# Path weights mixed without transposes, a rounded identity, and other banks for one batch's token tiles

## What was changed

The path weights are now stored with input features on the partitions, as the stage needs them, so TensorE does not transpose them. `mod` then varies along a row: its 16x128 column block is transposed once by TensorE (after step 5 of the first layer), copied out by ScalarE, written to a buffer in memory, and read back as rows on all partitions. GpSimd multiplies one half of each path tile by its row, VectorE the other half, and VectorE adds them; before, ScalarE and VectorE scaled by a column. The path stage's tiles are read from `path_t` in SBUF and no longer from banks 6 and 7. The identity added in the fold's last step is a rounded (fp32r) copy. The third batch's first token tile moves from bank 4 to bank 2, the three others to banks 0, 1 and 2.

```diff
+        mod_row = fold[:, 0:L, :]
...
-                return bank[6 + k % 2][:, :]
+                return path_t[:, k, :]
...
-        LATE_BANK = {1: 2, 2: 0, 3: 1}
-        LAST_SLICE = {1: 5, 2: 6, 3: 7}
+        LATE_BANK = {0: 2, 1: 0, 2: 1, 3: 2}
+        LAST_SLICE = {0: 5, 1: 6, 2: 7}
...
                 if g == 2 * RING:
+                    sp.wait_ge(mod_turned, 1)
+                    sp.dma_start(mod_pool, mod_t[:, :]).then_inc(rows_out, 16)
+                if g == FT - 2:
+
+                    sp.wait_ge(llo, KT)
+                    sp.wait_ge(rows_out, 16)
+                    sp.dma_start(mod_row, mod_pool.rearrange("(l c) p -> l (c p)", l=L).partition_broadcast(P)).then_inc(
+                        rows_in, 16)
...
+            nc.gpsimd.tensor_tensor(ident_r[:, :], ident[:, :], ident[:, :], ALU.mult).then_inc(const_done, 1)
...
+            pool.wait_ge(rows_in, 16)
             for l in range(L):
                 for j in range(KT):
+                    g = at["P", l, j]
+                    pool.wait_ge(raw_in[g % RING], raw_value(g))
+                    first = raw_slot[g % RING][:, 0:D]
+                    nc.gpsimd.tensor_tensor(first, first, mod_row[:, l, 0:D], ALU.mult).then_inc(path_scaled, 1)
                     pool.wait_ge(path_mixed, l * KT + j + 1)
...
-            def path_scale(l, j):
...
+            def mod_turn():
+
+                act.wait_ge(mod_mm, 1)
+                nc.scalar.activation(mod_t[:, :], bank[1][0:2 * L * KT, 0:P], ACT.Copy).then_inc(mod_turned, 1)
...
                 ent_split(0, k)
+                if k == MOD_STEP + 1:
+                    mod_turn()
...
+                dve.wait_ge(raw_in[g % RING], raw_value(g))
+                dve.wait_ge(rows_in, 16)
+                own.inc(nc.vector.tensor_tensor(second, second, mod_row[:, l, D:2 * D], ALU.mult), dve)
                 dve.wait_ge(path_scaled, l * KT + j + 1)
...
-                nc.vector.scalar_tensor_tensor(path_t[:, j, :], slot[:, D:2 * D], trig_col[:, 0, c:c + 1],
-                                               slot[:, 0:D], ALU.mult, ALU.add).then_inc(path_mixed, 1)
+                if l:
+                    dve.wait_ge(stage_done, KT + j + 1)
+                nc.vector.tensor_tensor(path_t[:, j, :], second, slot[:, 0:D], ALU.add).then_inc(path_mixed, 1)
...
-                        nc.tensor.matmul(bank[first_bank + m][:, s], ident[:, :], ident[:, :], start=False,
+                        nc.tensor.matmul(bank[first_bank + m][:, s], ident_r[:, :], ident_r[:, :], start=False,
                                          stop=False)
...
-            def path_turn(n):
...
             for k in range(FT):
                 ent_step(0, k)
+                if k == MOD_STEP:
+                    pe.wait_ge(mod_done, 1)
+                    pe.wait_ge(q_lo, 2)
+                    nc.tensor.transpose(bank[1][0:2 * L * KT, 0:P], trig_col[:, 0, :], ident[:, :]).then_inc(mod_mm, 1)
...
-                if k in PATH_STEP:
-                    path_turn(PATH_STEP[k])
```

More of the change, by code:

```diff
@@ L97, in build @@
         ident = sb("ident", [P, P])
+        ident_r = sb("ident_r", [P, P], F32R)
         mb_h = sb("mb_h", [P, KT, 2 * D], F32R)
@@ L114, in build @@
         ones = sb("ones", [P, P])
+        mod_t = sb("mod_t", [2 * L * KT, P])
         trig_col = sb("trig_col", [P, 3, 2 * L * KT])
@@ L156, in build @@
         am_h, am_l = late_l[:, 0, :], late_l[:, 1, :]
+        mod_pool = nc.dram_tensor("mod_pool", (L * 2 * KT, P), F32, kind="Internal").ap()
         q_pool = nc.dram_tensor("q_pool", (NADAPT, 2, RANK, 2 * D), F32, kind="Internal").ap()
@@ L188, in build @@
         path_ready = sem("path_ready")
-        path_mm = sem("path_mm")
+        rows_out = sem("rows_out")
+        rows_in = sem("rows_in")
         hi_done = sem("hi_done")
@@ L203, in build @@
         mod_done = sem("mod_done")
+        mod_mm = sem("mod_mm")
+        mod_turned = sem("mod_turned")
         summed = sem("summed")
@@ L292, in build @@
         P_STEP = 11
+        MOD_STEP = 5
         SLICE_STEP = {1: 0, 2: 1, 3: 2, 5: 3, 6: 4, 8: 5, 9: 6, 10: 7}
@@ L326, in x_source @@
             return amp if bb < 2 else path_t
-        LATE_BANK = {1: 2, 2: 0, 3: 1}
-        LAST_SLICE = {1: 5, 2: 6, 3: 7}
+        LATE_BANK = {0: 2, 1: 0, 2: 1, 3: 2}
+        LAST_SLICE = {0: 5, 1: 6, 2: 7}
         def is_late(b, st, i):
-            return b == B - 2 and st == STAGES - 1 and i in LATE_BANK
+            return (b, st) == (B - 2, STAGES - 1) and i > 0
         def late_after(st):
@@ L348, in y_bank @@
         def y_bank(b, st, i):
-            return LATE_BANK[i] if is_late(b, st, i) else Y_BANK + i
+            return LATE_BANK[i] if (b, st) == (B - 2, STAGES - 1) else Y_BANK + i
         def used_before(b, st, i):
@@ L426, in _ @@
                 if g == 2 * RING:
+                    sp.wait_ge(mod_turned, 1)
[5 more added lines that the diff above has]
+                        rows_in, 16)
+                if g == 2 * RING:
                     sp.wait_ge(const_done, 5)
@@ L432, in batch @@
                 if b + 2 < B:
-                    sp.wait_ge(path_mm, 2 * KT)
+                    sp.wait_ge(stage_done, 3 * KT)
                     sp.wait_ge(xlo, (b + 2) * KT)
@@ L585, in stage_sum @@
                 if st % 2:
-                    act.wait_ge(path_mm, u - KT + 1)
+                    act.wait_ge(path_ready, (st // 2) * KT + k + 1)
                 elif k == 0:
@@ L699, in _ @@
                 if k < FT:
-                    for l in range(L):
-                        if k in PATH_LOAD[l]:
-                            path_scale(l, PATH_LOAD[l].index(k))
                     ent_split(1, k)
@@ L926, in path_mix @@
                 g = at["P", l, j]
-                c = (2 * l + 1) * KT + j
                 slot = raw_slot[g % RING]
+                second = slot[:, D:2 * D]
+                dve.wait_ge(raw_in[g % RING], raw_value(g))
+                dve.wait_ge(rows_in, 16)
+                own.inc(nc.vector.tensor_tensor(second, second, mod_row[:, l, D:2 * D], ALU.mult), dve)
                 dve.wait_ge(path_scaled, l * KT + j + 1)
-                if j == 0:
-                    if l:
-                        dve.wait_ge(path_mm, KT)
-                nc.vector.scalar_tensor_tensor(path_t[:, j, :], slot[:, D:2 * D], trig_col[:, 0, c:c + 1],
-                                               slot[:, 0:D], ALU.mult, ALU.add).then_inc(path_mixed, 1)
+                if l:
+                    dve.wait_ge(stage_done, KT + j + 1)
+                nc.vector.tensor_tensor(path_t[:, j, :], second, slot[:, 0:D], ALU.add).then_inc(path_mixed, 1)
             def stage_tile(st, k):
@@ L1330, in p_product @@
                 last.then_inc(p_mm, 1)
-            def path_turn(n):
[L1334 to L1341, removed]
+            pe.wait_ge(const_done, 7)
             pe.wait_ge(m_act, KT)
@@ L1408, in stage_product @@
                 before = used_before(b, st, i)
-                if is_late(b, st, i):
+                if (b, st) == (B - 2, STAGES - 1) and i in LAST_SLICE:
                     pe.wait_ge(s_act, (B - 1) * NSLICE + LAST_SLICE[i] + 1)
                 elif before is None:
-                    if i >= 2:
-                        pe.wait_ge(stage_done, 2 * KT + 1 + i)
+                    pass
                 elif before[1] == 0:
@@ L1520 @@
         "ent": np.concatenate([f("ent_w").transpose(0, 2, 1), f("ent_pw")], axis=2).reshape(L, FT, P, 2 * D),
-        "path": f("path_w").transpose(0, 1, 3, 2).reshape(L, 2, KT, P, D).transpose(0, 2, 3, 1, 4).reshape(L, KT, P, 2 * D),
+        "path": f("path_w").reshape(L, 2, KT, P, D).transpose(0, 2, 3, 1, 4).reshape(L, KT, P, 2 * D),
     }
```

## The program it belongs to

```python
c = x @ W.T + ((x @ A[idx].T) @ Bm[idx].T) * scalings[idx]
amp = sigmoid(c @ amp_w + amp_b)
ph = tanh(c @ ph_w + ph_b) * pi
h = (cos(ph) + sin(ph)) * amp
for l in range(2):
    ent = (h @ ent_w[l] + ent_b[l]) @ ent_pw[l] + ent_pb[l]     # 512 -> 2048 -> 512
    h = layer_norm(h + ent, ln3_g[l], ln3_b[l])
    mod = cos(phase[l]) + sin(phase[l])                          # 2 x 512, over output features
    t = einsum('bsd,pdf->pbsf', h, path_w[l]) + path_b[l]
    h = layer_norm(h + sum(t * mod[:, None, None, :], axis=0), ln4_g[l], ln4_b[l])
out = x + h
```

## Where the time went without the edit

| | |
|---|---|
| median of 3 runs (433.35 to 435.79) | 435.52 us |
| the profiled execution | 435.45 us |
| its span | 433.7 us |
| TensorE busy | 422.7 us (97%) |
| VectorE busy | 276.8 us (64%) |
| ScalarE busy | 248.6 us (57%) |
| GpSimd busy | 74.3 us (17%) |
| the chain that ended last: TensorE's share | 91% |

### Profiler output for the unedited kernel

The page is one execution under the profiler, slowest core; times in us unless marked ns, Lnnn a source line. Parts: engine busy times, 40 slices in busy tenths (PEclk is TensorE's granted clock), DMA queues, the critical chain, the costliest instruction groups (busy, mean ns, idle before and its releaser), DMA issues.

```text
span 433.7 us, 5223 instructions
## 1 busy us (share of the span) xinstructions
PE 422.7 (97%) x1864; PEld 341.4 (79%) x1864; DVE 276.8 (64%) x404; ACT 248.6 (57%) x405; POOL 74.3 (17%) x130
## 2 busy tenths in 40 slices
PE   8999999999999999999999999999999998999993
PEld 7888887888888887787888787888778786777882
DVE  4776996695297868634668372756828274268865
ACT  5826653685985686576645448654645584344331
POOL 3250000130021410000034310012340002610111
PEclk9999999999999999999999999999999999899998
DMA  7773664485155322000001600000220003001012
GB/s 268 259 290 105 225 229 158 156 281 174 57 193 171 104 92 97 2 0 0 2 25 50 242 1 2 0 24 2 97 97 2 0 2 98 0 2 48 0 50 97
DMA packets 12846, 40.12 MB, mean 93 GB/s; under 512 B 2322, under 2 KB 2322, under 8 KB 11796
## 3 DMA queue, kind: packets, MB, share of 16 engines
q1 hardware_dynamic: 12820, 39.78, 26.3%
HBM read 34.53 MB, written 5.24 MB: 92 GB/s over the span
## 4 chain that ended last, share of the span: by engine, by line
PE 91%; DVE 4%; issue 1%; POOL 1%; ACT 1%; DVEq 0%; POOLq 0%
PE bank L1432 36%; PE bank L1280 25%; PE bank L1359 20%; PE bank L1327 2%; PE bank L1363 2%; PE bank L1447 2%; PE bank L1267 1%; PE bank L1289 1%; DVE work L1060 1%; PE bank L1339 1%; PE bank L1450 1%; PE bank L1301 1%; PE bank L1387 1%; DVE raw L1143 1%; POOL root L504 0%
## 5 line engine op out<-in xcount | busy, mean ns | idle before, releaser
L1432 PE MATMUL bank<-h_h,stage_h 128*128 128x512 f32 x128 | 52.9, 413 | 1.9 <-DVE mod L1129 1.9
L1432 PE MATMUL bank<-h_l,stage_h 128*128 128x512 f32 x128 | 51.2, 400 | 0.0
L1432 PE MATMUL bank<-h_h,stage_l 128*128 128x512 f32 x128 | 51.1, 399 | 0.0
L1359 PE MATMUL bank<-x_h,mb_h 128*128 128x512 f32 x128 | 50.4, 393 | 0.0
L1359 PE MATMUL bank<-x_h,mb_l 128*128 128x512 f32 x128 | 49.9, 390 | 0.0
L1359 PE MATMUL bank<-x_l,mb_h 128*128 128x512 f32 x128 | 49.9, 390 | 0.0
L1098 DVE TENSOR_TENSOR fold<-bank,fold 128x512 f32<-128x512 f32 x8 | 5.5, 692 | 42.1 <-ACT fold L771 42.1
L1432 PEld LDWEIGHTS bank<-h_h,stage_h 128*128 128x128 f32 x128 | 24.4, 191 | 9.0 <-DVE mod L1129 2.3
L503 POOL TENSOR_TENSOR corr<-var,newton_a 128x2 f32<-128x2 f32 (+2 forms) x12 | 5.0, 418 | 144.9 <-DVE var L1118 144.2
L1432 PEld LDWEIGHTS bank<-h_l,stage_h 128*128 128x128 f32 x128 | 24.3, 190 | 6.7 <-issue 1.0
L1432 PEld LDWEIGHTS bank<-h_h,stage_l 128*128 128x128 f32 x128 | 24.4, 191 | 6.0
(11 more groups left out here) (222 smaller groups left out, 1049.1 us busy)
## 6 DMA issues: line engine op xcount, KB each, us to landing
raw<-in_ent SPq DMA_DIRECT2D x24, 512.0 KB, 3.9
work<-in_ent SPq DMA_DIRECT2D x8, 512.0 KB, 4.4
raw<-in_path SPq DMA_DIRECT2D x6, 512.0 KB, 4.2
raw<-in_xr SPq DMA_DIRECT2D x3, 1024.0 KB, 4.8
out<-raw SPq DMA_DIRECT2D x12, 256.0 KB, 2.5
fold<-in_ap SPq DMA_DIRECT2D x8, 256.0 KB, 5.8
amp<-in_xt SPq DMA_DIRECT2D x2, 1024.0 KB, 5.1
path_t<-in_xt SPq DMA_DIRECT2D x2, 1024.0 KB, 5.9
```

Of the source, the lines that this page charges most:

```text
L1359: nc.tensor.matmul(dst, a[:, k, c], v[:, k, :], start=k == 0 and n == 0, stop=False)
L1432: last = nc.tensor.matmul(dst, a, v, start=k == 0 and p == 0, stop=k == KT - 1 and p == 2)
```

## Expected

The prediction took TensorE, busy 422.7 of 433.7 us, as the limit: 435.5 - 3.5 - 1.2 - 1.9 + 0.15 + 2 = 431.1 us, stated as 430.8, range 428.3 to 433.6.

## On the chip

The kernel needs nearly the same time, 0.36% less.

The kernel after takes 433.49 us (median of 20 runs, 432.93 to 433.93), the kernel before 435.55 us beside it (20 runs): ratio over the runs 0.9964, interval 0.995 to 0.9977. The median is 2.06 us lower, inside 1%, where 430.8 us was forecast. The executions of before lie in two groups, 433.0 to 433.7 us (6 of 20) and 435.4 to 436.1 us (14 of 20), those of after in one; the profiled execution of before, 435.45 us, is from the upper group. Against the lower group alone, whose median is 433.3 us, the kernel after gains nothing.

What follows compares the result with a forecast made beforehand.

Steps and rivals of the forecast that it cites:

- The transposes: Mixed path weights: TensorE no longer transposes them; eight groups of four at 0.44 us each, 3.5 us taken off.
- The rounded identity: Fold's last step: eight full-float identity products cost 1.8 us; a rounded single pass was expected to give back 1.2.
- The wait for the token tile's bank: Fourth batch's first tile, sharing a bank with the third batch's first token tile: TensorE's 1.9 us wait goes.
- The wait in the first layer: First weight stage: ScalarE stops until step 5 ends, VectorE's subtraction ends late for step 7; with held-up loads, 2 us added.
- the small transpose: First layer, after step 5: TensorE's one added transpose of the factors, 0.15 us added.
- There VectorE runs some 10 us ahead: Path mixing: costs GpSimd and VectorE more, but VectorE's lead of some 10 us there means no term was added.

## Review

### Why the prediction was wrong

The measured gain of 2.06 us (435.55 to 433.49 us) is made by the bank move alone; the new way of mixing the path weights costs as much TensorE time in waits as it saves, and somewhat more. With only the token tiles' banks changed, the kernel took 431.4 us (ratio 0.9924, interval 0.9902 to 0.9946), which is faster than the whole change. With everything but the banks changed it took 435.75 us (ratio 1.0033, interval 1.0007 to 1.006).

- **The transposes, forecast at -3.5 us: right.** From the start of the first batch's third gate slice to the start of its sixth, a stretch that held the first four of the eight groups of transposes, TensorE took 24.4 us before (97.00 to 121.39) and 22.5 after (98.52 to 121.02): 1.9 us for four groups, 3.8 for eight.
- **The rounded identity, forecast at -1.2 us: right in kind, -0.9 us.** One identity product costs 0.11 us where it cost 0.22, and some 0.46 us came off in each of the two layers.
- **The wait for the token tile's bank, forecast at -1.9 us: mis-sized, -3.7 us.** The fourth batch's first tile waited for a bank that the third batch's first token tile still held. The wait of 1.87 us cost TensorE 2.1 us. Behind it, in the profiled execution, the granted clock (the share of full speed that TensorE got) was 0.52 from 368 to 371 us and matmuls came 0.43 us apart; that cost another 1.6 us. The forecast took the listed wait alone and left out what the clock did after it, which the spacing of the matmuls behind it shows. The low clock does not follow in every execution: with the banks as before and the rest of the change, the same wait was seen with the clock at 1.00. The executions of the kernel before lie in two groups of times (medians 433.3 and 435.8 us), and in 25 of them the mean granted clock was 0.996 or 0.997 in the lower group and 0.991 or 0.992 in the upper. That the lower group is those without the low clock fits, but no trace of such an execution of that kernel was taken, and the groups are 2.5 us apart, more than the 1.6 us above. Against the lower group the bank move alone still gains 1.9 us, about what the wait cost.
- **The wait in the first layer, forecast at +2 us: near, +1.6 us.** ScalarE now stops there until TensorE has transposed the block of `mod` factors, and copies it, ahead of its next weight tiles. The list of waits shows TensorE 0.97 us idle ahead of step 7 of the 16 weight steps (0 to 15). With the small transpose itself (0.11 us, taken at 0.15) and short gaps behind the wait, the stretch from the first weight step to the product at step 11 took 1.6 us more. With ScalarE's copy put three tiles later this stretch was within 0.12 us of the kernel before, and all later stretches of TensorE's work kept their lengths.
- **"There VectorE runs some 10 us ahead", for which the path mixing's cost was put at nothing: the step that failed.** For weight tiles it holds: in the kernel before, the second layer's last one was ready at 141.03 us and TensorE took it at 150.28. But at the end of that layer TensorE does not wait for a weight tile but for the bias columns, sums of biases that VectorE copies out of a bank, and VectorE makes these later: at 151.90 us, when TensorE wanted them at 153.95. The lead was 2 us. VectorE's idle time from 115.5 to 152.0 us was 5.5 us (31.0 busy of 36.5); after the change it is 0.7 of 38.4 us, and the columns come at 154.97. TensorE's two waits there, 0.88 and 2.56 us, cost 3.9 us in all, since 4.7 us less work shortened the stretch from the first layer's step 11 to the first batch's first stage by 0.8.
- **What filled VectorE.** Two things of like size. Its own added multiplication: without it, that stretch was 2.65 us shorter and the kernel took 430.4 us. And standstills beside GpSimd: without GpSimd's multiplications it was 3.06 us shorter and the kernel took 429.8 us. The two do not add up, as either nearly ends the waits. When GpSimd multiplied at the same moments into a buffer that nobody reads, and VectorE did not wait for it, only 0.38 us came back, so it is mostly its running, not the wait for its result, that costs. One operation of VectorE that takes 0.68 us alone took 1.78 us beside a GpSimd multiplication. The page "GPSIMD Engine Reference" of the Trainium skill (section "Specifications") has GpSimd sharing its memory interfaces with VectorE, with contention for VectorE instructions that have two inputs in SBUF; the trace agrees, with the 1.78 us above for an operation of two such inputs.
- **A third thing, read from the traces alone.** Just ahead of the bias columns, while GpSimd runs four additions for the first batch, a bias sum takes VectorE 1.77 us where it took 0.74, now that it reads a tile in SBUF and not in a bank, and the subtraction behind it 1.63 where it took 1.01. That is 1.65 of the 3.07 us by which the columns are later. No run took it out.

By the start times of TensorE's work the sum is +0.4 (start of the execution) +1.6 (first layer) -0.8 (second layer: 4.7 less work, 3.9 of waits) +0.5 (the first batch's first stage, in every kernel with the new mixing; its cause was not tried) -3.7 (the bank) = -2.0 us, the difference of the spans. The forecast had -3.5 -1.2 -1.9 +0.15 +2. Its miss of 2.7 us would have been larger without luck: the 1.8 us more from the bank hide part of the 3.9 us of waits that it left out.

### What to carry to other kernels

When an engine off the critical path is given work, take its lead where the limiting engine reads its last result of the stage, not where it reads the first ones, and count its idle time over the whole stretch against what it is given. Count also what a second engine's new operations do to it: here a GpSimd multiplication of 1.7 us cost VectorE about 1.1 us where the two met. A short wait of the matmul engine can cost more than it shows, so read the spacing of the matmuls after it. Such a cost comes in some executions and not in others, so a median can move by more or by less than the change is worth: here 2.06 us, and nothing against the executions at the higher clock. When one change has several parts, run the smallest one alone.

### What was not expected of the hardware

- After a wait of 1.87 us TensorE ran at a granted clock of 0.52 for some 3.5 us in an execution of the kernel before, and at 1.00 after the same wait in an execution of the whole change without the bank move; after waits of 2.56 and 2.6 us at the end of the second layer the profiled executions showed 1.00.
- A VectorE operation with one input in a bank and one in SBUF took 0.74 us while GpSimd was adding; the same sum with both tensors in SBUF took 1.77 us. That moving the tile from a bank to SBUF exposed it is read from these two traces; no run moved it back.
